# Attention with its side work spread over the steps: statistics, row buffers, transposes and prologue in another order

**Profiler page.** One profiled execution on the slowest core, in us unless ns is written; L12 is line 12 of the kernel. 1 busy time (PEld: TensorE's weight loads), 2 busy tenths in 40 slices (PEclk: granted clock), 3 DMA queues, 4 the chain that ended last, 5 costly groups with the idle time before them and its releaser, 6 DMA issues.

```text
span 1063.8 us, 17881 instructions
## 1 busy us (share of the span) xinstructions
PE 968.7 (91%) x6728; PEld 695.0 (65%) x6729; DVE 701.5 (66%) x1383; ACT 515.9 (48%) x630; POOL 103.7 (10%) x135
## 2 busy tenths in 40 slices
PE   4788998889988899897599999999999999999996
PEld 3533543345434344342299898999899989999986
DVE  6666656677566665765467887547474765657598
ACT  4367675665776666777623424214142432333211
POOL 1000000000000000000100011101010101010274
PEclk9998999899999999999889999999999999999999
DMA  9300000001001010020141004523233335151286
GB/s 339 156 1 1 20 22 1 21 20 40 1 1 40 1 41 1 20 100 1 45 169 45 21 27 163 197 70 141 96 133 114 130 107 188 59 198 55 92 253 205
DMA packets 30024, 88.64 MB, mean 83 GB/s; under 512 B 5136, under 2 KB 5136, under 8 KB 25872
## 3 DMA queue, kind: packets, MB, share of 16 engines
q1 hardware_dynamic: 23088, 65.34, 16.6%
q0 software_dynamic: 6880, 22.55, 7.0%
HBM read 65.33 MB, written 22.54 MB: 83 GB/s over the span
## 4 chain that ended last, share of the span: by engine, by line
PE 42%; DVE 4%; DMA 2%; issue 1%; POOL 1%; ACT 0%; POOLq 0%; ACTq 0%; DVEq 0%; SPq 0%
PE z_ps L1164 13%; PE u_ps L1164 13%; PE y_ps L1164 13%; PE xt_ps L1177 2%; DMA xg<-xn_dram,index 1%; DVE x_sb L1597 1%; POOL w_raw L1123 1%; PE z_ps L1158 0%; DVE y_sb L1553 0%; PE xt_ps L1190 0%; DVE g_sb L1538 0%; DVE x_lo L1374 0%; DVE u_lo L1526 0%; DVE stats L1380 0%; DVE x_sb L1557 0%
## 5 line engine op out<-in xcount | busy, mean ns | idle before, releaser
L615 ACT ACTIVATE probs<-scores 128x2048 f32<-128x2048 f32 x128 | 240.2, 1877 | 80.8 <-PE scores L267 79.9
L1164 PE MATMUL u_ps<-x_hi,w_sb 128*128 128x256 f32 x896 | 164.7, 282 | 4.3 <-issue 2.4
L1164 PE MATMUL z_ps<-u_hi,w_sb 128*128 128x256 f32 x896 | 167.1, 284 | 1.2 <-DVE u_lo L1526 1.2
L1299 ACT ACTIVATE u_hi<-u_ps,b_ug 128x256 fp32r<-128x256 f32 x112 | 47.0, 471 | 237.0 <-PE u_ps L1164 237.0
L1164 PEld LDWEIGHTS u_ps<-x_hi,w_sb 128*128 128x128 f32 x896 | 140.0, 190 | 7.2 <-issue 3.8
L1164 PE MATMUL y_ps<-w_sb,g_hi 128*128 128x512 f32 x448 | 141.1, 396 | 0.6 <-DVE g_lo L1543 0.6
L1164 PEld LDWEIGHTS z_ps<-u_hi,w_sb 128*128 128x128 f32 x896 | 140.5, 190 | 1.6 <-DVE u_lo L1526 1.6
L283 PE MATMUL o_ps<-probs,v_sb 128*17 128x512 f32 x1024 | 138.1, 612 | 1.0 <-ACT probs L615 1.0
L1164 PE MATMUL z_ps<-u_lo,w_sb 128*128 128x256 f32 x448 | 126.2, 282 | 0.0
L1164 PE MATMUL u_ps<-x_lo,w_sb 128*128 128x256 f32 x448 | 125.9, 281 | 0.0
L267 PEld LDWEIGHTS scores<-q_st,k_hi 32*128 32x128 f32 x512 | 25.2, 184 | 142.3 <-ACT probs L615 89.8
(11 more groups left out here) (210 smaller groups left out, 1501.2 us busy)
## 6 DMA issues: line engine op xcount, KB each, us to landing
w_raw<-w_all SPq DMA_DIRECT2D x27, 1024.0 KB, 6.9
y_dram<-y_sb SPq DMA_DIRECT2D x40, 256.0 KB, 2.1
ctx_raw<-ctx_t SPq DMA_DIRECT2D x4, 1024.0 KB, 6.4
out<-x_sb SPq DMA_DIRECT2D x16, 256.0 KB, 3.7
y_dram<-xt SPq DMA_DIRECT2D x1, 3584.0 KB, 17.0
x_sb<-x SPq DMA_DIRECT2D x1, 3072.0 KB, 18.3
xn_dram<-xn SPq DMA_DIRECT2D x12, 256.0 KB, 2.0
bd<-b_down SPq DMA_DIRECT2D x9, 256.0 KB, 3.1
```

Source lines behind the costliest of these rows:

```text
L615: nc.scalar.activation(probs[:, t % 2], scores[:], ACT.Exp).then_inc(p_ready, 1)
L1164: ins = nc.tensor.matmul(out_ps, stat[a], mov[b], start=(first and a + b == 0), stop=(last and a == 1), skip_group_check=True)
L1299: last = nc.scalar.activation(u_hi[:, c, :], u_ps[:, b, a, :], ACT.Identity, bias=b_ug[:, par, 0, c:c + 1])
```

**Old kernel.**

| what | value |
|---|---|
| time, median of 3 (lowest to highest) | 1064.69 us (1064.54 to 1066.73) |
| the profiled execution's own time, and its span | 1065.49 us, 1063.8 us |
| granted TensorE clock over the span | 0.977 of full |
| busy: TensorE matmul, VectorE, ScalarE, GpSimd | 968.7, 701.5, 515.9, 103.7 us |
| exponentials of attention (L615) | 128 of 1877 ns, first at 50.0 us, last at 516.6 us |
| values' products (L283) | 1024 of 612 ns, 138.1 us |

**Task.**

```python
x = x + xattn(layernorm(x), ctx, Wq, Wk, Wv)
x = x + ffn(layernorm(x), Wr, br, gate_bias, Wup, ..., Wsd, bsd)

def xattn(x, context, Wq, Wk, Wv):
    q, k, v = heads(x @ Wq.T), *heads_of_pairs(context @ Wk.T, context @ Wv.T)
    q, k = rmsnorm(q), rmsnorm(k)
    return merge(softmax(q @ k.T / 4) @ v)

def ffn(x, ...):
    gate = x @ Wr + br
    ids = top_k(gate + gate_bias, 2); probs = softmax(gate at ids)
    u = x @ Wup + bup; eo = (silu(u @ Wgate + bgate) * u) @ Wdown + bdown     # per expert
    return sum(probs * eo) + shared_expert(x)
```

**Patch.**

- Statistics: the four tiles' statistics for the next sequence, which stood in step 7 of one unit, stand in steps 0, 1, 6 and 7 of it; those of the second layer norm go to steps 6 and 7 of one unit and 0 and 1 of the next.
- The row buffer `xn` has four tiles in place of two: tiles 0 and 1 for the first layer norm, 2 and 3 for the second.
- Layer-norm transposes stand in other steps. The first one goes through `bank_a`, the others through `tr`; the third one's two parts are both made by VectorE. The second layer norm's transposes all go through `tr`, spread over two units in place of one.
- `sums_q` is taken one unit earlier (step 7, for the unit after next), and `root2_q`, `square_q` and `root2_k` stand a step later on ScalarE.
- In the prologue the row transposes stand after two of the four chunks of k, `sum_q(0)` after one value tile, and one value tile (number 2) is made in step 2 of the first unit.
- Two weight loads of the expert stage are issued ahead of the last stores of normalized rows.

```diff
-        xn = asb("xn", [P, 2, D])
+        xn = asb("xn", [P, 4, D])
...
@@ GpSimd
             root(0, 0)
-            pool.wait_ge(first_t, BT)
@@ SyncE
+                    sp.wait_ge(b_ready, B_AT["q", UNITS - 1] + 1)
+                    for m in range(2):
+                        sp.dma_start(w_raw[:, m], w_all[0, :, m]).then_inc(raw_loaded[m], 16)
                 for i in range(BT):
...
-            sp.wait_ge(b_ready, B_AT["q", UNITS - 1] + 1)
-            for m in range(2):
-                sp.dma_start(w_raw[:, m], w_all[0, :, m]).then_inc(raw_loaded[m], 16)
@@ TensorE
             def norm_transposes(b, i):
-                begin("tr", TR_AT, ("t", b, i), tr_free)
+                if i:
+                    begin("tr", TR_AT, ("t", b, i), tr_free)
+                    at, ready = tr, tr_ready
+                else:
+                    begin("a", A_AT, ("t", b, i), a_free)
+                    at, ready = bank_a, a_ready
...
             def norm2_transposes(b, i):
-                if i == 1:
-                    begin("b", B_AT, ("l", b, i), b_free)
-                    at, ready = bank_b, b_ready
-                elif i == 3:
-                    begin("a", A_AT, ("l", b, i), a_free)
-                    at, ready = bank_a, a_ready
-                else:
-                    begin("tr", TR_AT, ("l", b, i), tr_free)
-                    at, ready = tr, tr_ready
+                begin("tr", TR_AT, ("l", b, i), tr_free)
                 pe.wait_ge(n2_ready, tile_of(b, i) + 1)
-                four_transposes(at, xn[:, i % 2, :]).then_inc(ready, 1)
+                four_transposes(tr, xn[:, 2 + i % 2, :]).then_inc(tr_ready, 1)
...
@@ TensorE, between(u, s)
                 if s == 0:
-                    if behind and g == 1:
-                        norm2_transposes(b - 1, 0)
+                    if u + 1 < UNITS:
+                        k_chunk(u + 1, 2)
                     if more and g == 2:
                         norm_transposes(b + 1, 2)
-                    if u + 1 < UNITS:
-                        k_chunk(u + 1, 2)
+                    if behind and g == 3:
+                        norm2_transposes(b - 1, 2)
...
-                    if more and g >= 2:
-                        begin("b", B_AT, ("v", b + 1, 2 * g - 4), b_free)
-                        v_all(bank_b[:], b + 1, 2 * g - 4).then_inc(b_ready, 1)
-                    if behind and g == 1:
-                        norm2_transposes(b - 1, 1)
+                    if u == 0 or (more and g >= 2):
+                        use = ("v", b + 1, 2 * g - 4) if u else ("v", 0, 2)
+                        begin("b", B_AT, use, b_free)
+                        v_all(bank_b[:], *use[1:]).then_inc(b_ready, 1)
...
-                    if s == 3 and behind and g == 1:
-                        gates(b - 1, 0)
-                    if s == 4 and behind and g == 1:
-                        norm2_transposes(b - 1, 2)
+                    if s == 3 and behind and g == 2:
+                        norm2_transposes(b - 1, 0)
+                    if s == 3 and behind and g == 3:
+                        norm2_transposes(b - 1, 3)
                     if s == 4 and behind and g == 2:
+                        norm2_transposes(b - 1, 1)
+                    if s == 4 and behind and g == 3:
                         gates(b - 1, 2)
...
-                        if behind and g == 1:
-                            norm2_transposes(b - 1, 3)
+                        if more and g == 1:
+                            norm_transposes(b + 1, 0)
                 elif s == 6:
+                    if more and g == 1:
+                        norm_transposes(b + 1, 1)
                     if ahead:
                         k_chunk(u + 2, 0)
-                    if more and g == 1:
-                        norm_transposes(b + 1, 0)
-                else:
-                    if ahead:
-                        sum_q(u + 2)
-                        k_chunk(u + 2, 1)
-                    if more and g == 1:
-                        norm_transposes(b + 1, 1)
+                    if behind and g == 2:
+                        gates(b - 1, 0)
+                elif ahead:
+                    k_chunk(u + 2, 1)
+                    sum_q(u + 2)
@@ TensorE, prologue
-            for c in range(DC):
-                k_chunk(0, c)
+            k_chunk(0, 0)
+            k_chunk(0, 1)
             for i in range(BT):
...
+            k_chunk(0, 2)
+            k_chunk(0, 3)
             sum_k(0)
             for part in range(3):
                 q_passes(0, part)
-            for mt in range(MT):
-                v_all(scores[:, mt, :], 0, mt).then_inc(first_v, 1)
+            v_all(scores[:, 0, :], 0, 0).then_inc(first_v, 1)
             sum_q(0)
+            v_all(scores[:, 1, :], 0, 1).then_inc(first_v, 1)
+            v_all(scores[:, 3, :], 0, 3).then_inc(first_v, 1)
@@ ScalarE, before_exp(u, s)
                 if s == 0:
-                    if more and g == 2:
-                        norm_high(b + 1, 1)
                     if nxt:
                         log_q(u + 1)
                 elif s == 1:
-                    if more and g == 2:
-                        norm_high(b + 1, 2)
...
+                elif s == 3:
+                    if nxt:
                         root2_q(u + 1)
...
+                elif s == 6:
+                    if more and g == 1:
+                        norm_high(b + 1, 0)
                     if nxt:
                         root2_k(u + 1)
-                elif s == 6:
+                else:
+                    if more and g == 1:
+                        norm_high(b + 1, 1)
                     if u + 2 < UNITS:
                         square_q(u + 2)
@@ VectorE, step(u, s)
+                coming = 1 if u == 0 else b + 2 if g == GROUPS - 1 else BATCH
+
+                def stat1(i):
+                    if coming < BATCH:
+                        if u == 0 and i == 0:
+                            dve.wait_ge(x_rest, 16)
+                        stat(tile_of(coming, i), mv[:, i, :])
+
                 if s == 0:
-                    if nxt:
-                        sums_q(u + 1)
+                    stat1(0)
+                    if behind and g == 1:
+                        stat(tile_of(b - 1, 2), mv2[:, 2, :])
                     if more and g == 2:
-                        norm_low(b + 1, 1)
-                        norm(b + 1, 3)
+                        norm_both(b + 1, 2)
+                elif s == 1:
+                    stat1(1)
                     if behind and g == 1:
-                        norm2_out(b - 1, 0)
-                    if more and g == 2:
-                        norm_low(b + 1, 2)
-                elif s == 1:
+                        stat(tile_of(b - 1, 3), mv2[:, 3, :])
+                        ask_roots(mv2, 1)
+                    if behind and g == 2:
+                        norm2(b - 1, 1)
+                    if behind and g == 3:
+                        norm2_out(b - 1, 2)
...
+                    if u == 0:
+                        v_out(0, 2)
...
+                    if more and g == 1:
+                        norm(b + 1, 0)
...
                 elif s == 4:
+                    if behind and g == 2:
+                        norm2_out(b - 1, 0)
+                    if behind and g == 3:
+                        norm2_out(b - 1, 3)
                     if nxt:
                         first_root_k(u + 1)
                         stack_q(u + 1, 1)
...
+                elif s == 6:
+                    if more and g == 1:
+                        norm_low(b + 1, 0)
                     if nxt:
                         newton_k(u + 1)
+                        stack_k(u + 1, 0)
+                    stat1(2)
...
+                    if behind and g == 2:
+                        gates_out(b - 1, 0)
+                    if u + 2 < UNITS:
+                        sums_q(u + 2)
                     if nxt:
                         stack_k(u + 1, 1)
-                    ahead = 1 if u == 0 else b + 2 if g == GROUPS - 1 else BATCH
-                    if ahead < BATCH:
-                        if u == 0:
-                            dve.wait_ge(x_rest, 16)
-                        for i in range(BT):
-                            stat(tile_of(ahead, i), mv[:, i, :])
+                    stat1(3)
+                    if coming < BATCH:
                         ask_roots(mv, 0)
...
```

More of the change, by code:

```diff
@@ L137, in uses @@
         def uses(bank):
-            order = {"a": [("k", 0), ("k", 1)], "b": [("q", 0), ("q", 1)],
+            order = {"a": [("k", 0), ("k", 1)], "b": [("q", 0), ("q", 1), ("v", 0, 2)],
                      "tr": [("sum_k", 0), ("sum_q", 0), ("sum_q", 1)]}[bank]
@@ L143, in uses @@
                 if bank == "a":
-                    order += [("v", b + 1, 2 * g - 3)] * (more and g >= 2) + [("l", b - 1, 3)] * (behind and g == 1)
```

(161 more changed lines are left out.)

45 lines of the change are left out of this document (13 added, 32 removed).

**Predicted.** TensorE was taken to bound the attention loop where undisturbed, but to wait beside side work. Terms of 11, 7, 4 and 3 us sum to 25 us of 1064.7, so 1040 us, range 1024 to 1056.

**After the run.** New time over old: 0.9683, so faster.

The changed kernel takes 1031.4 us (median of 9 runs, 1029.14 to 1039.77) against 1065.65 us for the kernel before on the same chip; the ratio is 0.9683, 95% interval 0.9657 to 0.971. The profiled execution took 1033.22 us, its span is 1030.8 us and its mean granted clock 0.985. The first exponential starts at 43.46 us instead of 50.04, the last at 481.93 instead of 516.56: the prologue gave 6.6 us, the loop between them 28.0 us (466.5 to 438.5), and the rest of the span is 1.7 us longer (547.2 to 548.9).

The account below looks back on a forecast made before the run.

Parts of the forecast that it names:

- the four terms: Predicted savings: statistics 11 us, transposes 7 us, clock 4 us, prologue 3 us; sum 25 us of 1064.7.
- A burst of four statistics ahead of the sums holds up three unit ends: Attention loop: ScalarE's logarithm and exponential wait; one statistic per step and earlier sums of q save 11 us.
- Transposes in other steps with four row buffers: Layer-norm transposes in the loop: TensorE's 12.6 us wait for a VectorE copy falls by half or more, 7 us.
- Clock, half of the loss in three stretches comes back: Three disturbed loop stretches lose 2.9, 1.7 and 3.5 us of clock; fewer gaps return half, 4 us.
- Prologue, an idle of 3.70 us before the second projection of q goes: Prologue: TensorE idles 3.70 us for qn; first sums of q earlier, behind one value tile, save 3 us.
- The single transpose bank could hold up the sums behind it: Second layer norm's VectorE copies: twelve new waits of 2.7 us, 32 us, about 1072 us; chance of slower 0.08.

**Why the prediction was right, and what in it was wrong.**

The time forecast was 1040 us with a range of 1024 to 1056, faster; it is 1031.4. The side and the range held, but of the four terms one was far too small and one came to nothing.

The main cause of the outcome is the place of one VectorE copy, the sums of q: with it alone moved ahead of the last stack of k, the kernel before fell from 1068.98 to 1042.96 us, 26 of some 34 us; with it alone moved back, the changed kernel rose from 1031.4 to 1053.12 us (shortest run 1049.01; ratio to the kernel before 0.9893 instead of 0.9683). In the old place the copy stood behind all that VectorE had to do at a unit's end, and ScalarE's logarithm, the next exponential and the scores behind it waited for it, 4.18 us even at a unit end without statistics. With the copy alone moved, the logarithm's waits for it at unit ends fell from 35.0 to 6.7 us.

- "A burst of four statistics ahead of the sums holds up three unit ends; one statistic per step and earlier sums give 11 us": the chain was right (copy, logarithm, exponential, scores) and so was the size at those three ends; the number of places was not. With the copy alone moved, the three units that end in a burst became 12.4 us shorter, but the loop became 26.2 us shorter. I took the statistics for the obstacle and the earlier sums for a detail; in fact the stacks of k and the normalizations ahead of the copy delayed other unit ends as well. The trace had said so: 12 waits of the logarithm for VectorE, 37.6 us in all from 50 to 500 us, of which 19.7 us at unit ends without a burst. Early sums and one statistic per step together took 30 us off the kernel before. Spreading is worth 5.2 us at the last exponential once the sums are early, most of it in the one unit where the burst meets the weight splits; with the sums late it was worth 9.2 us (1062.32 to 1053.12).
- "Transposes in other steps with four row buffers, half of 12.6 us, 7 us": this step failed. With the old transposes and two buffers put back, the kernel took 1034.34 us, a ratio of 0.965 against 0.9683, no difference clear of their intervals, and the last exponentials are 0.45 us apart. The 12.6 us that TensorE waited before a transpose were read as a wait for the layer norm's own copies. The row names its releaser, L737 of VectorE's sequencer, and line 737 is the release of `tr` in `sums_q`. It was the same late copy: with the sums early and nothing else changed the row shrank to 2.2 us, and only 1.8 us of waits for another release of the bank took its place. The new steps also make unit 6 (counted from 0) long, 37.59 us against 33.15 with the old steps, which shorter units elsewhere make up.
- "Clock, half of the loss in three stretches comes back, 4 us": right in kind, low in size. By the granted clock of each unit the loss fell from 11.7 to 3.5 us. These 8 us are no gain beside the early sums but part of it: with the copy alone moved the loss was already 3.5 us (0.93 in unit 0, 0.94 in unit 1, 1.00 behind them).
- "Prologue, an idle of 3.70 us before the second projection of q goes, 3 us": the idle is gone, and the size is near by one profile of each kernel. Added to early sums and spread statistics, the new prologue brought the first exponential from 49.80 to 43.31 us, but the value tile that it moves into the first unit made that 2.8 us longer (24.39 to 27.19); the last exponential came from 485.55 to 482.38 us, 3.2 us earlier. The kernels with the new prologue start their first exponential anywhere from 40.96 to 43.91 us, so 3 us is no more than their scatter.
- "The single transpose bank could hold up the sums behind it, 32 us": such waits came, 7.2 us of TensorE for the second layer norm's copy out of that bank, not 32.

The sum came within 9 us because the early sums gave far more than their term and so paid for the transposes' term too; that part of the agreement is luck. The stretch behind the last exponential is 1.7 us longer in the changed kernel's profile; over the profiles of the eight kernels it lies between 547.2 and 552.0 us, and what sets it was not tried.

**What to carry to other kernels.**

When an engine's in-order list feeds the next turn of a loop, look first at where in the list the item stands that another engine waits for, and count the times of that wait, not only its longest one: moving one copy ahead of work that is needed later gave 26 us, spreading the work that stood ahead of it 5 to 9. Follow each releaser to its source line before a wait is given to a cause: two waits with different names (a transpose, a logarithm) had one and the same copy behind them. Going after the transposes did not help: with the copy and the statistics put back in their old places, all other parts of the change together gave 3.7 us.

**What the runs showed of the hardware.**

A gap can cost more than its own length, and a short gap can too. In unit 4 of the kernel before, TensorE had idled 4.15 us; from 1.4 us after the gap's end matmuls of 128x512 took 0.63 us where they had taken 0.39, and from 175.24 to 178.68 us the granted clock is 0.50, which is 1.7 us. A second such stretch begins at 199.15 us, in an idle of 2.63 us, and the unit as a whole has 0.92. In the changed kernel that unit has 1.00. In the changed kernel's unit 6 an idle of 1.80 us is followed by five such matmuls of 0.63 us, 0.43 us from start to start instead of 0.23, and the unit has 0.95. The full clock is 2.4 GHz, and the slow matmuls are at the lower level of 1.2 GHz. Not each such gap does it: in the changed kernel with the copy of the sums of q put back in its old place TensorE idled 2.12 us up to 160.02 us, and the granted clock of the unit around it (158.11 to 184.00 us) is 1.00. A sum of waits alone leaves the clock out.
